# Forty-eight of 784 tiles of an edge pass take their table rows from one-hot products instead of gathers

**Trace summary.** The page is one execution under the profiler, slowest core; times in us unless marked ns, Lnnn a source line. Parts: engine busy times, 40 slices in busy tenths (PEclk is TensorE's granted clock), DMA queues, the critical chain, the costliest instruction groups (busy, mean ns, idle before and its releaser), DMA issues.

```text
span 3141.3 us, 43460 instructions
## 1 busy us (share of the span) xinstructions
PE 1988.1 (63%) x12631; PEld 1560.9 (50%) x12632; DVE 1635.2 (52%) x4075; ACT 1337.6 (43%) x3335; POOL 1966.0 (63%) x2030
## 2 busy tenths in 40 slices
PE   0068788598585855556555556566666666665667
PEld 0056554354353855556555555355555555554544
DVE  7989999777644422222222222455444454444453
ACT  5289987211112633435334332444433453334322
POOL 0777777502326777777777775477777777777700
PEclk9555655698785555555555555787777887778778
DMA  1000000392002222222222220352223232333272
GB/s 39 1 1 2 2 2 1 58 180 33 6 14 70 67 54 53 53 53 52 54 53 52 54 52 23 105 121 81 79 78 78 79 79 77 78 79 80 62 166 58
DMA packets 172645, 183.05 MB, mean 58 GB/s; under 512 B 68506, under 2 KB 145414, under 8 KB 171667
## 3 DMA queue, kind: packets, MB, share of 16 engines
q1 hardware_dynamic: 100801, 99.30, 14.8%
q0 software_dynamic: 64960, 78.47, 10.2%
q10 hardware_dynamic: 6656, 2.40, 0.3%
HBM read 153.41 MB, written 26.60 MB: 57 GB/s over the span
## 4 chain that ended last, share of the span: by engine, by line
POOL 41%; DVE 19%; issue 17%; PE 15%; ACT 3%; DMA 2%; DVEq 1%; PEldq 0%; ACTq 0%; SPq 0%; PEld 0%; POOLq 0%
POOL adj_again_middle L1653 41%; DVE adj L689 4%; PE psum L1201 4%; DVE oh_dst L718 3%; PE psum L1197 2%; PE psum L1773 2%; DMA adj_again_middle<-gather_table,gidx_s 2%; ACT sq_src L657 1%; DVE runs L453 1%; PE psum L1809 1%; DVE adj_again_middle L1725 1%; ACT oh_src L669 1%; PE psum L1455 1%; DVE rank L462 1%; DVE adj L613 1%
## 5 line engine op out<-in xcount | busy, mean ns | idle before, releaser
L1653 POOL DMA_INDIRECT adj_again_middle<-gather_table,gidx_s x1568 | 1502.2, 958 | 553.5 <-issue 471.8
L1725 DVE TENSOR_TENSOR adj_again_middle<-adj_again_middle,psum 128x256 f32<-128x256 f32 x1176 | 442.9, 418 | 1136.0 <-DMA adj_again_middle<-gather_table,gidx_s 843.9
L1773 PE MATMUL psum<-rel_parts,oh_t 128*128 128x96 bf16 (+1 forms) x4704 | 564.0, 288 | 706.8 <-DVE adj_again_middle L1725 553.7
L1693 ACT ACTIVATE adj_again_middle<-cst,lo_s 128x125 f32<-128x125 f32 x1664 | 527.1, 388 | 1066.9 <-PE psum L1809 1063.5
L1773 PEld LDWEIGHTS psum<-rel_parts,oh_t 128*128 128x128 bf16 x4704 | 415.6, 127 | 825.4 <-issue 584.8
L1809 PE MATMUL psum<-adj_again_middle,oh_s 128*125 x3328 | 737.2, 381 | 23.3 <-issue 18.5
L1809 PEld LDWEIGHTS psum<-adj_again_middle,oh_s 128*125 128x125 f32 x3328 | 660.3, 287 | 48.3 <-issue 41.9
L296 POOL DMA_INDIRECT sorted_edges<-rec,row_i x392 | 391.2, 998 | 213.4 <-issue 127.3
L764 PE MATMUL psum<-oh_dst,oh_src 128*125 128x300 bf16 (+2 forms) x784 | 332.9, 515 | 74.1 <-DVE oh_dst L718 56.0
L1697 ACT ACTIVATE oh_s<-adj_again_middle,cst 128x500 f32<-128x500 f32 x416 | 296.2, 712 | 13.6
L657 ACT ACTIVATE sq_src<-cst,x 128x125 bf16<-128x125 f32 x744 | 235.7, 389 | 17.9 <-SPq L222 12.0
(11 more groups left out here) (413 smaller groups left out, 1331.7 us busy)
## 6 DMA issues: line engine op xcount, KB each, us to landing
tb<-sorted_types SPq DMA_DIRECT2D x392, 128.0 KB, 3.2
adj_again_middle<-gather_table,gidx_s POOLq DMA_INDIRECT x1568, 2.5
adj_saved<-adj SPq DMA_DIRECT2D x6, 2734.4 KB
adj_again_middle<-adj_saved SPq DMA_DIRECT2D x3, 2734.4 KB
sorted_edges<-rec,row_i POOLq DMA_INDIRECT x392
adj_again_last<-adj_saved SPq DMA_DIRECT2D x2, 2734.4 KB
adj_again_first<-adj_saved SPq DMA_DIRECT2D x1, 2734.4 KB
adj_saved<-adj SPq DMA_DIRECT2D x6, 317.4 KB
```

The lines of the kernel that those rows point to most:

```text
L1653: nc.gpsimd.indirect_dma_start(gx[g % DEEP][:, k, :], None, table_d[d], bass.IndirectOffsetOnAxis(ap=gidx_s[:, t:t + 1], axis=0),).then_in ...
L1693: sq = nc.scalar.activation(sq_s[:, k, :], iota[:, 0:LO], ACT.Square, bias=lo_s[:, t:t + 1], scale=-1.0)
L1725: mul = v.tensor_tensor(part_prod[:, u * SUB:(u + 1) * SUB, s, :].rearrange("p g (a f) -> p g a f", a=2), rows[:, :, s * d // 2:(s + 1) * ...
L1773: mm = nc.tensor.matmul(ps_rel[:, k * RS:k * RS + W], oh_t[g % (AHEAD + 1)][:, (u * SUB + k) * P:(u * SUB + k + 1) * P], rel_parts[:, s, : ...
```

**Timings so far.**

| | before |
|---|---|
| time, median of 3 runs | 3146.71 us (3144.83 to 3147.55) |
| time of the profiled execution | 3143.51 us |
| span of its records | 3141.3 us |
| GpSimd busy | 1966.0 us (63%) |
| TensorE matmul busy | 1988.1 us (63%) |
| VectorE busy | 1635.2 us (52%) |
| ScalarE busy | 1337.6 us (43%) |
| GpSimd gathers (line 1653) in the chain that ended last | 41% of the span |

**Task.**

```python
def ccorr(a, b):
    fa = jnp.fft.rfft(a, axis=-1)
    fb = jnp.fft.rfft(b, axis=-1)
    return jnp.fft.irfft(jnp.conj(fa) * fb, n=d, axis=-1)

def direction(idx, etype, W):          # one half of the edges each
    row, col = (idx[0], idx[1])
    norm = compute_norm(row, col, n)   # dinv[row] * dinv[col]
    m = ccorr(x[col], rel_full[etype]) @ W
    m = m * norm[:, None]
    return jax.ops.segment_sum(m, row, num_segments=n)

in_res = direction(edge_index[:, :ne], edge_type[:ne], w_in)
out_res = direction(edge_index[:, ne:], edge_type[ne:], w_out)
loop_res = ccorr(x, loop_rel) @ w_loop
out = (in_res + out_res + loop_res) * (1.0 / 3.0) + bias
```

**Patch.** Twelve groups of the first pass (group 25 and every 14th after it, 48 tiles) are no longer gathered. The scaled spectra stay in SBUF, split into three bf16 parts, and the table index of each edge is stored to HBM and brought back broadcast over 125 partitions. Beside the 13 groups ahead of a picked one, two blocks of 125 nodes per group are worked off: VectorE makes a one-hot of 125 x 512 for the block, and TensorE adds four products (one for each tile, 192 columns) into two PSUM banks. When the picked group's turn comes, VectorE adds the three parts into rows. To free the banks, the first pass sums its directions in turn, as the second did already, so its first direction is moved to SBUF half-way, and the relation products alternate between two banks. The end of the pass scales and multiplies chunk by chunk. A few signals elsewhere reuse an earlier semaphore.

```diff
+        PICK_BLOCKS = 2
+        PICK_EVERY = 14
+        PICK_FIRST = 25
+        PICKS = 12
+        PICK_RING = 5
+        picked = [PICK_FIRST + PICK_EVERY * i for i in range(PICKS)]
...
+            def blocks_beside(self, g):
+
+                for i, G in enumerate(picked):
+                    begun = G - -(-BLOCKS // PICK_BLOCKS)
+                    if begun <= g < G:
+                        past = PICK_BLOCKS * (g - begun)
+                        return i, range(past, min(BLOCKS, past + PICK_BLOCKS))
+                return 0, ()
...
-                for g in range(GROUPS):
-                    if g >= DEEP:
-                        pool.wait_ge(mult_done.sem, 4 * (g - DEEP + 1) + mult_done.base)
+                for q, g in enumerate(fetched):
+                    if q >= DEEP:
+                        pool.wait_ge(mult_done.sem, 4 * (fetched[q - DEEP] + 1) + mult_done.base)
...
-            split_pass = first_half is not None
+            SUM_BANKS = -(-BLOCKS * d // BANK)
+            REL_BANKS = 1 if SUM_BANKS + 2 > 8 else 2
...
+                            if picks is not None and g + PICK_EVERY - RING in picked:
+                                i = picked.index(g + PICK_EVERY - RING)
+                                if i == 0:
+                                    sp.wait_ge(dsts_stored.sem, 16)
+                                if i >= 2:
+                                    sp.wait_ge(pick_ones_made.sem, BLOCKS * (i - 1))
+                                t = picked[i] * GROUP
+                                sp.dma_start(picks.dst[i % 2], dst_d.rearrange("(a t) p -> a (t p)", a=1)[:, t * P:(t + GROUP) * P]
+                                             .to_broadcast([LO, GROUP * P])).then_inc(dsts_in[i % 2].sem, 16)
...
+                        def part_step(n):
+
+                            h, at = n // 4, n % 4
+                            whole, parts = picks.scaled[h], picks.parts[h]
+                            if n >= 1:
+                                dve.wait_ge(parts_made.sem, n)
+                            step = [lambda: v.tensor_copy(parts[:, :, 0, :], whole),
+                                    lambda: v.tensor_tensor(picks.rem, whole, parts[:, :, 0, :], ALU.subtract),
+                                    lambda: v.tensor_copy(parts[:, :, 1, :], picks.rem),
+                                    lambda: v.tensor_tensor(parts[:, :, 2, :], picks.rem, parts[:, :, 1, :], ALU.subtract)][at]
+                            step().then_inc(parts_made.sem, 1)
+
+                        def pick_ones(i, b):
+
+                            n = i * BLOCKS + b
+                            if b == 0:
+                                dve.wait_ge(dsts_in[i % 2].sem, 16 * (i // 2 + 1))
+                            if n >= PICK_RING:
+                                dve.wait_ge(pick_done.sem, n - PICK_RING + 1)
+                            h = picked[i] // (GROUPS // 2)
+                            v.tensor_scalar(picks.ones[n % PICK_RING], picks.dst[i % 2], float(-LO * (b + h * BLOCKS)), part[0:LO, :],
+                                            ALU.add, ALU.is_equal).then_inc(pick_ones_made.sem, 1)
+
+                        def picked_rows(i):
+
+                            dve.wait_ge(pick_done.sem, (i + 1) * BLOCKS)
+                            parts = psum[:, 4 * BANK:6 * BANK].rearrange("p (a w) -> p a w", w=BANK)[:, :, 0:6 * d] \
+                                .rearrange("p a (k s f) -> p a k s f", s=3, f=d)
+                            rows = picks.rows.rearrange("p (a k) f -> p a k f", k=2)
+                            v.tensor_copy(rows, parts[:, :, :, 0, :]).then_inc(pick_out.sem, 1)
+                            for s in (1, 2):
+                                dve.wait_ge(pick_out.sem, 3 * i + s)
+                                v.tensor_tensor(rows, rows, parts[:, :, :, s, :], ALU.add).then_inc(pick_out.sem, 1)
+                            dve.wait_ge(pick_out.sem, 3 * i + 3)
...
-                            dve.wait_ge(gathered[g % DEEP].sem, 16 * GROUP * (g // DEEP + 1) + gathered[g % DEEP].base)
+                            if g in fetched:
+                                q = fetched.index(g)
+                                dve.wait_ge(gathered[q % DEEP].sem, 16 * GROUP * (q // DEEP + 1) + gathered[q % DEEP].base)
+                            else:
+                                picked_rows(picked.index(g))
...
+                            if picks is not None:
+                                if 2 <= g < 10:
+                                    part_step(g - 2)
+                                i, blocks = picks.blocks_beside(g)
+                                for b in blocks:
+                                    pick_ones(i, b)
+                            if g == middle:
                                 dve.wait_ge(group_done.sem, HALF_SPANS + group_done.base)
                                 v.tensor_tensor(first_half, psum[0:LO, 0:BLOCKS * d].rearrange("p (b f) -> p b f", f=d),
                                                 over_blocks(dinv_half[:, :, 0], BLOCKS, d), ALU.mult).then_inc(half_kept.sem, 1)
...
-                            if i >= 1:
-                                pe.wait_ge(mult_done.sem, i * (4 // SUBS) + mult_done.base)
+                            if i >= REL_BANKS:
+                                pe.wait_ge(mult_done.sem, (i - REL_BANKS + 1) * (4 // SUBS) + mult_done.base)
...
+                        def pick(i, b):
+
+                            n = i * BLOCKS + b
+                            if n == 0:
+                                pe.wait_ge(parts_made.sem, 8)
+                            if b == 0 and i:
+                                pe.wait_ge(pick_out.sem, 3 * i)
+                            pe.wait_ge(pick_ones_made.sem, n + 1)
+                            for k in range(GROUP):
+                                mm = nc.tensor.matmul(psum[:, picks.place(k):picks.place(k) + 3 * d],
+                                                      picks.ones[n % PICK_RING][:, k * P:(k + 1) * P],
+                                                      picks.parts[picked[i] // (GROUPS // 2)][:, b, :, :].rearrange("p s f -> p (s f)"),
+                                                      start=(b == 0 and k % 2 == 0), stop=False, skip_group_check=True)
+                            mm.then_inc(pick_done.sem, 1)
...
+                            if picks is not None:
+                                i, blocks = picks.blocks_beside(g)
+                                for b in blocks:
+                                    pick(i, b)
...
-                LEAD = CHUNKS if T == 1 else 4
-                turned_to = [[7, 1], [0, 2]] if T == 1 else [[7, 0], [1, 2]]
-                product_to = [1, 4] if T == 1 else [3, 4]
+                LEAD = 2 if T == 1 else 4
+                turned_to = [[4], [5]] if T == 1 else [[7, 0], [1, 2]]
+                product_to = [6, 7] if T == 1 else [3, 4]
```

More of the change, by code:

```diff
@@ L182, in gnn_stack, with anew @@
         psum = ctx.enter_context(nc.psum_tensor("psum", [P, 8 * BANK], F32))
+        def anew(signal, counted):
+            signal.base = counted
+            return signal
         load = signal("load")
@@ L1630, in gnn_stack, with __init__, take, place @@
         OH_S = 8
+        PICK_BLOCKS = 2
[4 more added lines that the diff above has]
+        picked = [PICK_FIRST + PICK_EVERY * i for i in range(PICKS)]
+        pick_done, pick_ones_made, pick_out, parts_made, dsts_stored = (
+            signal(n) for n in ("pick_done", "pick_ones_made", "pick_out", "parts_made", "dsts_stored"))
+        dsts_in = [signal(f"dsts_in{u}") for u in range(2)]
+        class Picks:
+            def __init__(self, middle_f32, pairs, d):
+                first = DEEP * GROUP * d + 2 * GROUP * d + KEPT * d + GROUP * LO
+                self.d = d
+                def take(rows, n):
+                    nonlocal first
+                    first += n
+                    assert first <= middle_f32.shape[1]
+                    return middle_f32[0:rows, first - n:first]
+                self.scaled = [take(LO, BLOCKS * d).rearrange("p (b f) -> p b f", f=d) for _ in range(2)]
+                self.rem = take(LO, BLOCKS * d).rearrange("p (b f) -> p b f", f=d)
+                self.rows = take(P, GROUP * d).rearrange("p (g f) -> p g f", f=d)
+                self.dst = [take(LO, GROUP * P) for _ in range(2)]
+                self.dst_t = take(CH, 2 * NCH * P).rearrange("t (c s) -> t c s", s=P)
+                W = 3 * BLOCKS * d
+                self.parts = [pairs[0:LO, h * W:(h + 1) * W].rearrange("p (b s f) -> p b s f", s=3, f=d) for h in range(2)]
+                at = 2 * W
+                self.ones = [pairs[0:LO, at + u * GROUP * P:at + (u + 1) * GROUP * P] for u in range(PICK_RING)]
+                assert at + PICK_RING * GROUP * P <= pairs.shape[1]
+            def place(self, k):
+                return (4 + k // 2) * BANK + k % 2 * 3 * self.d
```

(68 more changed lines are left out.)

17 lines of the change are left out of this document (9 added, 8 removed).

**Predicted.** GpSimd's serial gathers were taken to bound the first edge pass: 3146.7 - 60 (48 gathers) + 7 (slower gathers) - 3 (shorter end) = 3091 us, 8 in 10 between 3079 and 3112; faster 0.92, same 0.03, slower 0.05.

**Outcome.** The edit saved 1.3% of the run time.

The kernel with the change takes 3109.41 us (median of four runs, 3103.75 to 3110.53); the kernel before took 3147.13 us beside it. The ratio is 0.9871, 95% interval 0.9856 to 0.9885: some 38 us less. That is inside the predicted range, near its upper end. Of the 56 us that the sum forecast, about a third did not come.

What follows compares the result with a forecast made beforehand.

Steps and rivals of the forecast that it cites:

- the sum: Whole kernel: 3146.7 - 60 (gathers) + 7 (slower gathers) - 3 (end of the pass) = 3091 us.
- What bounds the pass: First edge pass: GpSimd's serial gathers set the pace at 1.25 us each; 48 fewer save 60 us.
- TensorE's load: First pass: 100 products, 19 us per picked group; 14 groups need 56 us against 65 us of gathers, so beside the path.
- What VectorE costs the gathers: First pass: VectorE rises to about 50% busy; a gather takes 957 ns instead of 947, 7 us back over 736 gathers.
- two stretches: Profile stretches in the first pass (VectorE 28% busy, gather 947 ns) and second pass (54% busy, gather 957 ns).
- strongest way to the other side: First pass: VectorE's fp32 compares block GpSimd as long as they run, 168 us back, near 3250 us; slower given 0.05.
- The store between the halves: Half-way through the first pass: storing the first direction's sums takes about 5 us, hidden in the ring.
- the ring of gathered groups: Buffer between GpSimd's gathers and their consumers: holds 16 groups, so a consumer's short wait does not reach GpSimd.
- The end of the pass: End of the first pass: half the scaling is already done, so some 3 us of its 3.9 us go.

**Why the size was off: the new compares hold the gathers up.**

The kernel became about 38 us faster because GpSimd, which issues one indirect gather after another through the first pass, issues 48 fewer of them; it gained a third less than forecast, mainly because VectorE's new one-hot compares make the remaining gathers longer.

**What bounds the pass: right.** The forecast was that GpSimd sets the pace and that 48 gathers at 1.25 us are worth 60 us. By the profile of before one gather takes 986.5 / 784 = 1.258 us with its idle time, so 60.4 us. GpSimd never waited for a consumer with the change either: the idle time before its gathers stayed at 0.30 us, put down to issue.

**TensorE's load: right in kind, over-priced in size.** The forecast was 19 us of products for each picked group, beside the path. They took 0.154 us each, 15.4 us for the 100 of a group, and the granted clock was 0.65 between 1100 and 1300 us, where it had been 0.50, with TensorE 71% busy instead of 56%. With 1152 of the 1200 products left out the kernel took 3108.97 us, in one run, against 3109.41: they cost no time that shows.

**What VectorE costs the gathers: the step that failed.** The forecast priced it at 10 ns a gather, 7 us in all, from two stretches in which VectorE was busy 28% and 54%. Measured: 979 ns against 954, unrounded 24.8 ns a gather, 736 x 24.8 = 18.2 us. The price does not go by VectorE's busy share but by which instruction runs, and when. The 48 gathers with a new compare (one fp32 input in SBUF, bf16 output in SBUF, 512 columns) and no addition running over their start took 1089 ns on average, where the median gather took 944. With the compares reading the same numbers from PSUM, 153 gathers started in that way and took 944 ns; VectorE was busier still (58% instead of 47%), but the first pass fell by 12.0 us, its gathers to 962 ns, and the kernel to 3095.14 us (ratio to the kernel before 0.9825, 0.9809 to 0.9842, against 0.9871, 0.9856 to 0.9885). With 295 of 300 compares left out, the pass fell by 14.4 us. With the products left out and the compares kept, gathers stayed at 981 ns. So the compares are the main cause: 14.4 of the 18.2 us. The two stretches that the forecast read hold no instruction of this form on VectorE, and could not show its price. The 10 ns themselves were weak: they came from counts with gathers cut at the ends of the stretches; over whole passes the kernel before has 954 and 962 ns in one profile, and 956 and 976 in another.

The Trainium skill, page "SBUF — State Buffer", section "Who interferes with whom", says that VectorE and GpSimd share one pair of SBUF ports, that a `tensor_scalar` may run in a mode that takes both ports, and that GpSimd, which writes descriptors for its gathers, is then blocked if it comes second; a PSUM operand excludes that mode by the page "VectorE: DVE Perf Modes", section "Why PSUM operands drop a tier". The runs agree with both: gathers that start under a compare, and under no addition, took 1089 ns with its source in SBUF and 944 ns with its source in PSUM, where a compare is also slower (743 against 482 ns). How much of the time is lost the runs settle: leaving out 295 compares, 0.396 us each from start to start (117 us), gave back 14.4 us, so GpSimd lost about an eighth of the time that they run.

The forecast's strongest way to the other side was this same mechanism at full length: 168 us back and a slower kernel. The mechanism is there; 14.4 us is what it cost, less than a tenth of that.

**The rest of the lost time in the pass**, 18.2 - 14.4, about 4 us, stays with the compares left out. It is the price of another piece of new work on VectorE that the forecast left out: four subtractions that split the tables, with both inputs in SBUF and 1.8 us long, run over the starts of four gathers, which take 2.88, 1.96, 1.43 and 1.44 us instead of 0.94, 3.9 us together. (Two profiles of the kernel before have 986.5 and 988.0 us for this pass, so the account is good to a microsecond or two.)

**The store between the halves: right in kind.** The forecast put the store of the first direction's sums at about 5 us, hidden in the ring of gathered groups. It took VectorE 1.8 us, and GpSimd's idle time before a gather stayed at 0.30 us.

**The end of the pass: missed.** The forecast took 3 us off for the shorter scaling. On the chain the scaling shrank from 3.89 to 1.10 us, but TensorE's transposes and products there grew from 4.05 to 7.32 us, as eight of the transposes had run beside the scaling before. The stretch from the last gather of the first pass to the first of the second shrank only from 52.7 to 52.1 us, and to 51.4 us with no group picked.

**The sum after the fact:** 60.4 - 18.2 + 0.5 = 42.7 us by the profiles, against 37.7 us by the medians (36 to 45 us by the interval). The two misses, 11.2 us at the gathers and 2.5 us at the end of the pass, both took gain away; the time still lay in the range because its upper end stood 21 us above the sum. The parts of the change other than the picks cost 4 us (1 to 7) in a kernel without picks, some of it within the terms above. The second pass looked 9 us longer with the change, but a second profile of the kernel before showed 1003.6 us there as well, where the first had shown 993.0: a single profile of before was the wrong measure.

**What to carry to other kernels.**

When GpSimd's gathers set the pace, price work that is added to VectorE by the form of the instruction and where its operands lie, not by VectorE's busy share: an fp32 compare from SBUF cost the gathers 49 ns each (14.4 us / 295), while the same compare from PSUM, half again as long, cost at most a sixth of it (12.0 of the 14.4 us came back). To move work off a serial queue is worth its full pitch there, but look for what the replacement does to the items that stay in the queue. And before a stretch that the change does not touch is explained, profile the kernel before a second time.

**What the runs showed of the hardware that was not expected.**

An addition on VectorE with both inputs in SBUF lengthens a gather only when it runs over the gather's start. In the second pass of the first profile of before, where these additions are 692 ns long, those that begin 1.1 to 1.2 us after the start of one gather (13 of them) made the next one 468 ns longer on average, those that begin 0.9 to 1.0 us after it (5 of them) 252 ns, and those that begin in the first 0.7 us (139 of them) changed neither that gather nor the next. Ten that began at most 0.043 us before the next gather left it as it was and took 727 to 766 ns themselves. So small shifts in when a gather lands decide how often the next one is hit, and the two profiles of the same kernel before differ by 10.6 us in their second passes.

The bf16 compare of edge types, also a `tensor_scalar` on 512 columns in SBUF, acts at the same place. In the second pass of that profile ten of these compares began 0.095 to 0.15 us ahead of a gather's start with no other VectorE instruction over it; these gathers took 1009 to 1068 ns, 1046 on average. One of them:

```profile
2395.20 0.35 DVE L1717 TENSOR_SCALAR oh_t<-tb,cst 128x512 bf16<-128x512 bf16 x1
2395.30 1.06 POOL L1653 DMA_INDIRECT adj_again_middle<-gather_table,gidx_s  x1 [0.30 <-issue]
```

Where it begins after the gather's start, no effect was seen: 140 gathers of the first pass overlap it and a product, and no addition, all but one of them in this way, and took 943 ns on average.

A new compare also counts later in a gather. With the change, where the addition ended 0.130 to 0.145 us after a gather's start, the gather took 954 ns on average when one new compare began in its first 0.7 us (6 gathers), and 1051 ns when two did (51 gathers).
